# A sequential scan: the reads of the coefficient rows computed by GpSimd with halving additions instead of by VectorE

## What was changed

GpSimd gets a loop over all tokens of its own. It waits for the softmax weights, multiplies the live rows with them and adds halves: 32 to 32 columns, then 16, 8, 4, 2, and at last 1 to 1 into `reads`. VectorE no longer computes the product and the sum, and waits for them to be done before it scales the rows. The softmax weights announce themselves by a semaphore of their own.

```diff
-    PER = 850
+    PER = 818
+    POOL_PER = CH * 6
...
@@ block.gpsimd
                 pool.sem_inc(S["consts_ready"], 1)
+                with pool.Fori(0, Z.CHUNKS) as c:
+                    step.enter(c, POOL_PER)
+                    for tau in range(CH):
+                        t = c * CH + tau
+                        last = live(tau)
+                        use = last - 1
+                        pool.wait_ge(S["a_ready"], t + 1)
+                        if tau == 0:
+                            pool.wait_ge(S["reads_stored"], c * (16 * 33) + 1)
+                        step(pool.tensor_tensor(prod_a[:, 1:last, :], coefs[:, 1:last, :], a[:, :].unsqueeze(1).to_broadcast([P, use, N]), ALU.mult))
+                        for half in (32, 16, 8, 4, 2):
+                            step(pool.tensor_tensor(prod_a[:, 1:last, 0:half], prod_a[:, 1:last, 0:half], prod_a[:, 1:last, half:2 * half], ALU.add))
+                        pool.tensor_tensor(reads[:, 1:last, tau], prod_a[:, 1:last, 0], prod_a[:, 1:last, 1], ALU.add).then_inc(S["reads_done"], 1)
+                    step.leave(Z.CHUNKS)
...
@@ block.vector
-                        step(dve.tensor_scalar(a[:, :], e_a[:, :], rden[:, :], None, ALU.mult))
+                        dve.tensor_scalar(a[:, :], e_a[:, :], rden[:, :], None, ALU.mult).then_inc(S["a_ready"], 1)
+                        dve.wait_ge(S["a_ready"], t + 1)
...
-                        step.tick(mul(keep[:, :], omg[:, :], col(tau, Z.OMG2)))
-                        if tau == 0:
-                            dve.wait_ge(S["reads_stored"], c * (16 * 33) + 1)
-                        step(mul(prod_a[:, 1:last, :], coefs[:, 1:last, :], over_n(a[:, :], use)))
-                        total(reads[:, 1:last, tau], prod_a[:, 1:last, :]).then_inc(S["reads_done"], 1)
+                        step(mul(keep[:, :], omg[:, :], col(tau, Z.OMG2)))
+                        dve.wait_ge(S["reads_done"], t + 1)
                         step(mul(coefs[:, 0:last, :], coefs[:, 0:last, :], over_n(keep[:, :], last)))
```

More of the change, by code:

```diff
@@ L1292, in scan_tokens @@
                  "pads_ready", "turned_w", "w_oT_ready", "right_ready", "mixed", "turn_ready", "mixed_x", "mixed_o", "from_ready",
-                 "u_in_psum", "row_p_ready", "u_ready", "coefs_done", "snapped", "reads_done",
+                 "u_in_psum", "row_p_ready", "u_ready", "coefs_done", "snapped", "reads_done", "a_ready",
                  "turned_pair", "base_n_ready", "read_in_psum", "rT_copied", "chain", "act_chain")
```

## The computation

```python
def step(carry, tok):
    slots, St = carry
    q = tok @ sb_wq + sb_bq
    a = softmax(einsum('bd,bnd->bn', q, slots) / scale, -1)
    read = einsum('bn,bnd->bd', a, slots)
    slot_out = read @ sb_wo + sb_bo
    g = sigmoid(a)[..., None]
    slots = (1 - g) * slots + g * (a[..., None] * wr[:, None, :])
    ...                       # bindings, two delta-rule layers: xh
    supd = ba[..., None] * xh[:, None, :] @ sup_w + sup_b
    g2 = sigmoid(ba)[..., None]
    slots = (1 - g2) * slots + g2 * supd
    out = slot_out + xh @ op_w + op_b
    return ((slots, St), out)
```

## The kernel as it stood

| | before |
|---|---|
| median of three runs | 6387.82 us |
| profiled execution | 6386.49 us |
| its span | 6384.6 us |
| VectorE busy | 3786.0 us, 59% of the span |
| TensorE matmuls busy | 3147.0 us, 49% |
| ScalarE busy | 1423.6 us, 22% |
| GpSimd busy | 539.4 us, 8% |
| `prod_b` product, 128x1024, VectorE | 128 times, 1225 ns each |
| `bind` sum of it, VectorE | 128 times, 1220 ns each |

### Profiler output for the unedited kernel

The page is one execution under the profiler, slowest core; times in us unless marked ns, Lnnn a source line. Parts: engine busy times, 40 slices in busy tenths (PEclk is TensorE's granted clock), DMA queues, the critical chain, the costliest instruction groups (busy, mean ns, idle before and its releaser), DMA issues. The chain is left out here.

```text
span 6384.6 us, 87945 instructions
## 1 busy us (share of the span) xinstructions
PE 3147.0 (49%) x23986; PEld 2245.9 (35%) x23987; DVE 3786.0 (59%) x13230; ACT 1423.6 (22%) x5748; POOL 539.4 (8%) x629
## 2 busy tenths in 40 slices
PE   6771019992334444444444444444444558515860
PEld 4541017761122332322333232332323436314650
DVE  3346315543439879798897979879798244450111
ACT  2220003331112222222222222222222134301220
POOL 0000740005510000000000000000000000002012
PEclk8885559995565555555555555555555567657995
DMA  5002122223210010100001010010100200003431
GB/s 174 12 0 80 47 76 77 77 81 91 75 42 15 14 28 13 27 15 23 18 13 28 14 26 16 13 29 13 27 15 15 60 9 0 1 14 94 133 112 30
DMA packets 357804, 263.28 MB, mean 41 GB/s; under 512 B 92452, under 2 KB 310741, under 8 KB 355349
## 3 DMA queue, kind: packets, MB, share of 16 engines
q1 hardware_dynamic: 341031, 225.31, 12.5%
q0 software_dynamic: 16384, 33.59, 1.8%
HBM read 161.64 MB, written 97.62 MB: 41 GB/s over the span
## 5 line engine op out<-in xcount | busy, mean ns | idle before, releaser
L1436 PE MATMUL banks<-scan_prod_e,scan_same_b 128*128 128x64 f32 x1728 | 399.3, 423 | 165.2 <-DVE scan_prod_e L1634 165.2
L1436 PEld LDWEIGHTS banks<-scan_prod_e,scan_same_b 128*128 128x128 f32 x1728 | 375.4, 328 | 240.1 <-DVE scan_prod_e L1634 240.0
L1451 PE MATMUL banks<-ident,scan_no 32*16 32x32 f32 x2048 | 77.6, 230 | 490.8 <-DVE scan_no L1763 490.8
L1981 POOL MEMSET mha_head<- 128x8 f32 x1 | 0.1, 105 | 3373.7 <-POOLq L80 3373.7
L1488 PE MATMUL banks<-ident,scan_aK 32*64 32x16 f32 x512 | 50.6, 272 | 413.4 <-DVE scan_aK L1634 413.4
L1451 PEld LDWEIGHTS banks<-ident,scan_no 32*16 32x16 f32 x2048 | 42.2, 101 | 587.5 <-issue 579.9
L2453 DVE COPY experts_y<-banks 128x256 f32<-128x256 f32 x64 | 27.2, 425 | 325.5 <-PE banks L2411 325.5
L842 PE MATMUL banks<-w_up,experts_xT 128*128 x576 | 209.5, 446 | 0.3 <-DVE experts_xT L881 0.3
L642 POOL DMA_INDIRECT dispatched<-dispatch_stage,dispatch_put x192 | 197.7, 1030 | 57.3 <-issue 57.3
L1617 ACT COPY scan_oT<-banks 128x32 f32<-128x32 f32 x256 | 47.6, 186 | 693.4 <-PE banks L1451 693.4
L1488 PEld LDWEIGHTS banks<-ident,scan_aK 32*64 32x64 f32 x512 | 37.1, 198 | 443.4 <-DVE scan_aK L1634 422.7
(11 more groups left out here) (611 smaller groups left out, 9499.6 us busy)
## 6 DMA issues: line engine op xcount, KB each, us to landing
scan_in_rep<-record SPq DMA_DIRECT2D x524, 64.2 KB, 1.9
experts_w<-in_L_ffn_w_dram SPq DMA_DIRECT2D x128, 256.0 KB, 2.8
experts_x<-dispatched SPq DMA_DIRECT2D x288, 64.0 KB, 1.8
results<-experts_y SPq DMA_DIRECT2D x288, 64.0 KB, 1.6
dispatched<-attn_zeros SPq DMA_DIRECT2D x1, 16384.0 KB, 60.0
record<-scan_in_rec SPq DMA_DIRECT2D x8, 1028.0 KB, 4.1
dispatched<-attn_zeros SPq DMA_DIRECT2D x1, 8192.0 KB, 88.1
scan_keep_all<-keep SPq DMA_DIRECT2D x8, 1024.0 KB
```

Of the source, the lines that this page charges most:

```text
L1436: mm = pe.matmul(A_, same_b[:, :], prod_e[:, i, :], start=i == 0, stop=i == last - 1)
L1451: mm = pe.matmul(OT_[32 * j:32 * j + DH, :], no[B * j:B * j + B, :], core.ident[B * j:B * j + B, B * j:B * j + B], start=True, stop=True)
```

## On the chip

New time over old: 1.0107, so slower.

The changed kernel takes 1.0107 times as long as before (95% interval 1.0092 to 1.0121): 6388 x 1.0107 = 6456 us, 68 us slower.

The account below looks back on a forecast made before the run. The prediction took VectorE, which nearly every part of a serial token waits for, to bound the scan. Removal gain and SBUF delay summed to 6388 - 63 + 90 = 6415 us, range 6325 to 6510.

Parts of the forecast that it names:

- What the removal gives: Scan, VectorE between softmax and coefficient update: of 137 us taken off, 0.49 us a token, 63 us, shortens the path.
- GpSimd's time and lateness: GpSimd's product and halvings in the scan: 2.8 us a token, 3.9 with twice for the elements; seldom late.
- The price of the two engines in SBUF: Scan: VectorE's products with two SBUF operands wait for the GpSimd operation under way; 0.7 us a token, 90 us.
- The fifth: Scan: the share of GpSimd's 3.9 us a token assumed to delay VectorE, 0.7 us a token, 90 us.
- The two meetings that the prediction named: Scan: VectorE's wide product and first halving meet GpSimd operations; delay put at 0.7 us a token, 90 us.

## Afterwards

### Why the direction was right and the size too small

**The main cause.** The kernel is 68 us slower because VectorE's products and sums of tiles in SBUF, and its addition of a constant to such a tile, wait until the instruction with which GpSimd is reading SBUF has ended. Taking the product and the sum from VectorE is worth 65 us (with GpSimd left idle the kernel took about 6323 us, before 6388); GpSimd's work on them costs 133 us (6456 - 6323; the scans of the two traces differ by 3113.5 - 2983.8 = 130 us), and the six groups of VectorE instructions beside it (`E + 1` and five products), unchanged in shape and count, are 132.0 us longer. Some three quarters lie in one place: `E + 1`, VectorE's addition of 1 to 64 columns, rose from 175 to 928 ns, for it comes right behind the start of GpSimd's product, whose mean is 992 ns. With the product alone on GpSimd the kernel took about 6417 us, 94 us over the idle one, all of it in `E + 1`.

**What the removal gives: right.** The prediction said that only 63 of the 137 us lie on the path, since behind the vector `w3`, from which TensorE makes the next projection, VectorE would stand idle before that projection instead. Measured: 65 us (40 to 89 by its interval), with VectorE idle for 65.6 us at that place against 9.7 before. That is 56 of the 72 us that were not gained; the rest lies in no one group.

**GpSimd's time and lateness: in time, as predicted; the 3.9 us by luck.** The prediction priced GpSimd at 3.9 us a token, twice VectorE's time for each element plus 0.25 us for the start of each of the seven operations, and expected it to be in time. VectorE never waited for the reads, and GpSimd took 3.9 us. But the price had no holding in it, and the 3.9 us have: halvings that met nothing took about 0.2 us and 2.07 ns a column (201 ns for 4 columns, 722 for 256), and with that, an estimate, a mean token's five halvings come to 1.7 us and all seven operations to 2.9 us; in the other 1.0 us GpSimd was itself held. The price was too high because a start is nearer 0.2 us, and because the 1.05 us of VectorE that it doubled contain VectorE's own starts. Twice for each element was right: 2.07 ns on GpSimd ((1428 - 502) / 448, from the products of 576 and 128 columns) against 1.04 on VectorE ((752 - 352) / 384). The Trainium skill, GPSIMD Engine Reference, section on performance versus the Vector engine, gives 4497 against 2293 ns at 2048 elements, 1.96 times; the trace agrees, with 2.07 against 1.04 ns for each element.

**The price of the two engines in SBUF: the step that failed.** The prediction put the hold at about a fifth of GpSimd's 3.9 us, 0.7 us a token, 90 us, and named the wide product and the first halving as the meeting. That VectorE would wait was right; how long was not: it measured 133 us, 1.04 us a token, so the sum came to +27 instead of +68 us. The fifth was a guess with no row behind it. The timeline before the change had what was needed. The softmax weights `scan_a` release both engines at the same moment, VectorE's next instruction but one is `E + 1` (L1714), and GpSimd's first instruction is its longest:

```profile
3703.85 0.25 DVE L1710 TENSOR_SCALAR scan_a<-scan_e_a,scan_rden 128x64 f32<-128x64 f32 x1
3704.14 0.21 DVE L1634 TENSOR_TENSOR scan_aK<-scan_a,scan_coefs 32x64 f32<-32x64 f32 x1
3704.28 0.17 DVE L1714 TENSOR_SCALAR scan_E<-scan_E 128x64 f32<-128x64 f32 x1
```

Product against short instruction gives nearly a whole product, 0.75 us, of loss. The two meetings that the prediction named cost VectorE little. The wide product (`prod_b`, 1024 columns) lost only 67 ns in the mean (1225 to 1292), for there it was GpSimd that waited: an addition of 28 columns took 1.10 us beside it. The first halving fell mostly beside VectorE's reciprocal, which isn't held; the product behind it, `w2K`, rose from 225 to 243 ns.

**What takes part in it.** With `E + 1` as an addition of two tiles in SBUF it took 958 ns; with its one input in PSUM, 204 ns; with two inputs in SBUF beside a GpSimd instruction that only writes, for 1020 ns, 206 ns. Beside such a fill, begun 0.85 us or more before them, VectorE's next products of two tiles took their 225 and 218 ns as well. The reciprocal took 553 ns throughout, product beside it or not. The Trainium skill, SBUF — State Buffer, section on who interferes with whom, says that a VectorE instruction with two SBUF inputs contends with a GpSimd instruction that reads SBUF, not with one that only writes. The runs agree in both halves. The same section also counts the plain tensor_scalar among the operations that can enter a two-port mode, when its operands allow it, and so contend; the 928 ns against 204 from PSUM fit that, but which mode the instruction was in no run shows.

**A theory that fell on the way.** From the two traces I took the tensor_scalar form for the only one that is held. That came from reading means: the other products had only met short halvings. When GpSimd was made to start behind `E + 1`, the kernel still took about 6452 us, and the loss moved to the products `w2K` (225 ns before the change, 530 now), `gabn` (218 to 584) and `prod_b` (1225 to 1416).

### What to carry to other kernels

Moving arithmetic that reads SBUF from VectorE to an idle GpSimd was not paid for in GpSimd's time here but in the instructions of VectorE that met it. So list what VectorE issues while each GpSimd instruction runs, and charge the rest of that instruction to the first one that reads two tiles of SBUF, or is a tensor_scalar on a tile in SBUF. Here 137 us moved were worth 65 and cost 133. Long GpSimd instructions belong beside VectorE's reciprocals or PSUM inputs, or may be such as only write (beside the sum of the wide product only GpSimd's short last addition was seen in the token looked at, and that sum stayed at 1220 ns). Moving the start by one short instruction only moves the loss (about 6452 against 6456 us), and freeing one victim by a PSUM input gave back 43 of the 133 us.

### What was not expected of the hardware

- The wait works in both directions and by order of arrival: after the change, on GpSimd an addition of 20 columns took 1138 ns in the mean where one of 40 took 270, because it fell beside `prod_b`:

```profile
L1419 POOL TENSOR_TENSOR scan_prod_a<-scan_prod_a 128x20 f32<-128x20 f32 x24 | 27.3, 1138 | 1.9
...
L1419 POOL TENSOR_TENSOR scan_prod_a<-scan_prod_a 128x40 f32<-128x40 f32 x24 | 6.5, 270 | 1.9
```

- The profile counts the hold as busy time of the instruction that waits, not as idle time before it: `E + 1` shows 928 ns busy and 0.0 us idle. VectorE's busy share of the scan hardly fell (85% to 84%) although 137 us of work had left it. A mean that grows while shape and count stay is the sign to look for.
- A GpSimd fill of 1020 ns beside the same VectorE instructions cost nothing measurable (about 6322 us against 6323 with GpSimd idle).
